# Late scatter of rows by source in a four-model GNN kernel: a ring of four row buffers instead of three, and other shares of the scatter for the stages that carry it

## The chip, the cores and the metric

The kernel runs on one core of a Trainium2 chip. The metric is the device time of one execution in microseconds, lower is better. Times of single runs and one profiled execution are given below. The engines are TensorE (PE in the rows, PEld for its weight loads), VectorE (DVE), ScalarE (ACT), GpSimd (POOL) and SyncE (SP, whose DMA issues stand as SPq).

## What is computed

The reference takes 6,250 nodes with 128 features each and 106,250 directed edges (source `src`, target `dst`) with 128 features each, and runs four graph layers one after the other, each of the form x = x + layer(relu(layernorm(x))):

```python
x = x + _L0_gnn_ref(h, edge_index, edge_attr_128, ...)   # sums of neighbours and of edge features by dst, then a small MLP
x = x + _L1_gnn_ref(h, edge_index, edge_weight1, ...)    # two transformer convolutions (softmax by dst), batch norm
x = x + _L2_gnn_ref(edge_index, h, edge_attr_128, ...)   # two attentions, one by src and one by dst, then an MLP
x = x + _L3_gnn_ref(h, edge_index, ...)                  # messages summed by src, then an MLP
```

Layers 0 and 1 and one attention of layer 2 need the edges sorted by target. The other attention of layer 2 and all of layer 3 need them sorted by source. The softmaxes and sums are over all edges that share a node, so the sorted order is what lets them be made as matrix products with one-hot matrices.

## The kernel before

**Sorting.** `order_edges` (the first stage, to about 1330 us) computes for every edge a place in the order by target and a place in the order by source. It computes a row for each edge, stores the part that belongs to the order by source untouched, in edge order, in the DRAM table `rows_by_edge`, and scatters the part for the order by target at once to `rows_by_dst` (line 639, one indirect DMA of 128 rows each). The places by source stay in SBUF as `pos_s`.

**The late scatter.** The rows by source are needed only from layer 2 on. Class `LateRows` (line 663) moves them later: it reads `rows_by_edge` in 166 chunks (`CHUNKS_IN`) of five columns (`EB`), so 5 x 128 rows of 260 floats, and writes each column with one indirect DMA to its places in `rows_by_src`. Everything it does is on GpSimd's queue: one load of 650 KB per chunk (line 696), then five scatters (line 686). `attach(ph, block, chunks)` puts the next `chunks` chunks into a stage as that stage's GpSimd program. These are stages in which GpSimd has nothing else to do:

- `l0_edges`, a `sum_pass` (line 918): sums by target of the edge rows. SP loads 232 groups `l_edges_x<-rows_by_dst` of 264 KB into four slots, DVE makes one-hot matrices (line 828) and adds the sums (line 876), PE multiplies (line 863).
- `comb`, `combine_sums` (line 1739).
- `enter`, `enter_layer_1` (line 1905).
- `mix0` and `mix1`, `mix_and_batchnorm` for the two convolutions (line 2259).

The counts stand in `LATE` (line 1543), in that order. The last count is only an upper limit: `attach` stops at chunk 166, so `mix1` does the 29 that are left. The stage that reaches chunk 166 also writes 98 scatters of padding rows (`late_zero`) and one of the rest (`late_rest`), with no loads between them.

Every stage is a `Phase` with one block for all engines, and its semaphores are cleared behind a barrier of all engines. So the next stage begins on every engine only when the slowest engine is through, and GpSimd's program ends only when all its scatters have landed (the waits on `gone` at its end).

**The ring.** Chunk n uses buffer n mod `RB`. `load(n)` waits, on GpSimd, until the five scatters that last read this buffer have landed (`gone[u]`). In the loop, the load that is made before chunk n's scatters is that of chunk n + `ahead`, with `ahead = RB - 1 = 2`. With three buffers chunk n + 2 goes into the buffer of chunk n - 1, whose scatters are the ones just issued:

```python
            ahead = self.RB - 1
            for n in range(first, min(first + ahead, last)):
                load(n)
            for n in range(first, last):
                u, turn = (n - first) % self.RB, (n - first) // self.RB
                if n + ahead < last:
                    load(n + ahead)
                pool.wait_ge(come[u], (turn + 1) * 16)
```

Of the kernel before, what the change touches and what calls it, by code (L numbers as in the profile page):

```python
# [40 lines left out]
EB = 5  # L41
RB = 4
CHUNKS_IN = COLS // EB
# [56 lines left out]
def rows_of(ap):  # L100

    return ap.rearrange("(o n) -> o n", o=1)
# [168 lines left out]
def order_edges(kit, ins):  # L271

    nc = kit.nc
    with Phase(kit, "edges") as ph:
# [29 lines left out]
        w_edge = ph.sb("w_edge", [P, 2 * D])  # L304
        row = [ph.sb(f"row{u}", [P, EB, ROW]) for u in range(RB)]
        attr_t = [ph.sb(f"attr_t{h}", [P, 3, P]) for h in range(2)]
# [13 lines left out]
        rest_gone, rest_stored, pads_gone = ph.sem("rest_gone"), ph.sem("rest_stored"), ph.sem("pads_gone")  # L320
        attr_in = [ph.sem(f"attr_in{u}") for u in range(RB)]
        turned, copied, made, filled = (ph.sem(n) for n in ("turned", "copied", "made", "filled"))
        gone = [ph.sem(f"gone{u}") for u in range(RB)]
        stored = [ph.sem(f"stored{u}") for u in range(RB)]
        x = ph.sb("x", [P, NT, D])
# [22 lines left out]
        def _(sp):  # L348
# [15 lines left out]
            def store(n):  # L364
                u = n % RB
                sp.wait_ge(filled, 2 * n + 2)
                sp.dma_start(kit.rows_by_edge[:, n * EB:(n + 1) * EB, :], row[u][:, :, SROW0:ROW]).then_inc(stored[u], 16)
# [295 lines left out]
class LateRows:  # L663


    RB = 3

    def __init__(self, kit):
        self.kit, self.next = kit, 0
# [1 line left out]
    def attach(self, ph, block, chunks):  # L671
        kit, nc = self.kit, self.kit.nc
        first, last = self.next, min(self.next + chunks, CHUNKS_IN)
        self.next = last
        if first == last:
            return
        row = [ph.sb(f"late_row{u}", [P, EB, SROW]) for u in range(self.RB)]
        if last == CHUNKS_IN:
            zero = ph.sb("late_zero", [P, SROW])
            rest = ph.sb("late_rest", [REST, SROW])  # L680
            zeroed, rest_in, pads_gone, rest_gone = (ph.sem(f"late_{n}") for n in ("zeroed", "rest_in", "pads_gone", "rest_gone"))
        come = [ph.sem(f"late_come{u}") for u in range(self.RB)]
        gone = [ph.sem(f"late_gone{u}") for u in range(self.RB)]

        def scatter(pool, src, index, done, skip=False):
            pool.indirect_dma_start(
                out=kit.rows_s[:, :], out_offset=bass.IndirectOffsetOnAxis(ap=index, axis=0), in_=src, in_offset=None,
                **(dict(bounds_check=SLOTS - 1, oob_is_err=False) if skip else {})).then_inc(done, 16)

        @block.gpsimd  # L690
        def _(pool):
            def load(n):
                u, turn = (n - first) % self.RB, (n - first) // self.RB
                if turn:
                    pool.wait_ge(gone[u], turn * EB * 16)
                pool.dma_start(row[u][:, :, :], kit.rows_by_edge[:, n * EB:(n + 1) * EB, :]).then_inc(come[u], 16)

            ahead = self.RB - 1
            for n in range(first, min(first + ahead, last)):
                load(n)  # L700
            for n in range(first, last):
                u, turn = (n - first) % self.RB, (n - first) // self.RB
                if n + ahead < last:
                    load(n + ahead)
                pool.wait_ge(come[u], (turn + 1) * 16)
                for c in range(EB):
                    scatter(pool, row[u][:, c, :], kit.pos_s[:, n * EB + c:n * EB + c + 1], gone[u])
            if last == CHUNKS_IN:
                pool.dma_start(rest[:, :], kit.rest_by_edge[:, :]).then_inc(rest_in, 16)
                pool.memset(zero[:, :], 0.0).then_inc(zeroed, 1)  # L710
                pool.wait_ge(zeroed, 1)
                pool.memset(zero[:, SROW - REC:SROW - REC + 1], -1.0).then_inc(zeroed, 1)
                pool.wait_ge(zeroed, 2)
                for c in range(PADS):
                    scatter(pool, zero[:, :], kit.pads_s[:, c:c + 1], pads_gone, skip=True)
                pool.wait_ge(rest_in, 16)
                scatter(pool, rest[:, :], kit.pos_s[0:REST, COLS:COLS + 1], rest_gone)
            for u in range(self.RB):
                n = len(range(first + u, last, self.RB))
                if n:  # L720
                    pool.wait_ge(gone[u], n * EB * 16)
            if last == CHUNKS_IN:
                pool.wait_ge(pads_gone, PADS * 16)
                pool.wait_ge(rest_gone, 16)
# [154 lines left out]
def sum_pass(kit, name, by_src, rows=None, table=None, own=None, hot_rows=None):  # L879
# [7 lines left out]
    with Phase(kit, name) as ph:  # L887
# [29 lines left out]
        if rows is not None:  # L917
            kit.late.attach(ph, block, LATE["edges"])

# [620 lines left out]


NORM_STEPS = 8
LATE = {"edges": 68, "comb": 11, "enter": 20, "mix": (38, 40)}


def node_pass(kit, name, loads, sources, weights, outputs, stores, scratch=(), wide=(), before=None, after=None,
# [181 lines left out]
def combine_sums(kit, ins, y):  # L1728

    nc, v = kit.nc, kit.nc.vector  # L1730
    with Phase(kit, "comb") as ph:
# [6 lines left out]
        block = ph.block()  # L1738
        kit.late.attach(ph, block, LATE["comb"])

# [59 lines left out]
class PairTables:  # L1800
# [16 lines left out]
    def load(self, sp):  # L1817
        ins, l = self.ins, self.l
        for k, n in enumerate(("q", "k", "v", "skip")):
            sp.dma_start(self.w[:, k * D:(k + 1) * D], ins[f"L1_gnn_W{n}"][l]).then_inc(self.w_in, 16)  # L1820
            sp.dma_start(self.b[:, k * D:(k + 1) * D], rows_of(ins[f"L1_gnn_b{n}"][l]).broadcast_to([P, D])).then_inc(self.w_in, 16)
        sp.dma_start(self.we[:, :], rows_of(ins["L1_gnn_We"][l, 0]).broadcast_to([P, D])).then_inc(self.w_in, 16)
# [59 lines left out]
def enter_layer_1(kit, ins, x1, skip, own, kv):  # L1882

    nc, v = kit.nc, kit.nc.vector
    with Phase(kit, "enter") as ph:
# [18 lines left out]
        block = ph.block()  # L1904
        kit.late.attach(ph, block, LATE["enter"])
        N = len(BUNCH)
# [322 lines left out]
def mix_and_batchnorm(kit, ins, l, skip, make_next):  # L2229
# [8 lines left out]
    with Phase(kit, f"mix{l}") as ph:  # L2238
# [19 lines left out]
        block = ph.block()  # L2258
        kit.late.attach(ph, block, LATE["mix"][l])
        acc = kit.acc[:, 0:NT, 0:H * (C + 2)].rearrange("p t (h x) -> p t h x", h=H)  # L2260
# [629 lines left out]
```

## Time and profile before

| | us |
|---|---|
| median of 3 runs | 12995.59 (12990.47 to 13003.08) |
| the profiled execution, its own time | 13006.17 |
| its span in the trace | 13004.1 |
| GpSimd busy in the span | 7714.8 (59%) |
| DVE busy | 8106.9 (62%) |
| PE busy | 7924.4 (61%) |

The mean granted TensorE clock was 0.816 of full speed. The profiled execution lies 10.6 us above the median. The profile calls an engine busy only while an instruction runs; on GpSimd that is the time in which it makes the descriptors of a DMA. A DMA's landing is seen in the waits of others. The stages follow each other, so a busy share of the whole span says little; the stages in question are cut out below by their start and end.

### The profile page before, as it was taken

To read this page: it belongs to the slowest core of one execution; us is meant where nothing else is said; L and a number is where in the kernel's file an instruction comes from. 1 tells how busy PE (TensorE), PEld (TensorE's weight loads), DVE (VectorE), ACT (ScalarE), POOL (GpSimd) and SP (SyncE) were. 2 spreads that over 40 slices of the span, in tenths; PEclk is the share of its full clock that TensorE was granted. 3 is DMA by queue.
4 is the path that set the end of the run, shared out by engine and by line. 5 is a ranking of instruction groups with operands and counts; after the bars stand their busy time and mean duration, and the time that the engine had idled before them with its cause. 6 is when DMAs were issued, how large, how long until landed. Compare 5 with 4: busy or idle time off the path is not lost. (4 is left out here: it accounts for less than half of the span.)

```text
span 13004.1 us, 197251 instructions
## 1 busy us (share of the span) xinstructions
PE 7924.4 (61%) x55829; PEld 5834.5 (45%) x55829; DVE 8106.9 (62%) x24665; ACT 4646.5 (36%) x11986; POOL 7714.8 (59%) x7609
## 2 busy tenths in 40 slices
PE   2666632444477762477731566655666669867767
PEld 1444532444355551355520455544444434455555
DVE  9710532222499986599962899978999957522221
ACT  1343101222166660477720334334444423323320
POOL 5777456777577765777746566645666500067760
PEclk7888865555699996799965898878999989888885
DMA  5999864333777775677765988876777721122132
GB/s 170 301 309 311 248 209 131 105 104 104 187 210 212 212 174 179 187 214 214 213 149 150 231 255 256 255 187 203 200 200 200 187 61 29 36 53 52 52 47 85
DMA packets 1997775, 2236.94 MB, mean 172 GB/s; under 512 B 331915, under 2 KB 1627296, under 8 KB 1996635
## 3 DMA queue, kind: packets, MB, share of 16 engines
q1 hardware_dynamic: 1631195, 1189.67, 31.5%
q0 software_dynamic: 365504, 1034.65, 29.8%
q8 instruction: 465, 7.62, 0.2%
q14 instruction: 611, 5.01, 0.1%
HBM read 1529.77 MB, written 696.92 MB: 171 GB/s over the span
## 5 line engine op out<-in xcount | busy, mean ns | idle before, releaser
L1500 POOL DMA_INDIRECT l_attend_rows<-pair_table,idx_d x1856 | 1940.3, 1045 | 630.3 <-issue 559.6
L744 POOL DMA_INDIRECT l_sum_gat<-l_hw,idx_s x928 | 905.5, 976 | 1299.4 <-DVEq L927 1013.7
L876 DVE TENSOR_TENSOR acc<-acc,bank 128x129 f32 x1392 | 403.4, 290 | 1996.3 <-PE bank L863 1801.6
L1500 POOL DMA_INDIRECT l_attend_sent_gat<-latent_table,idx_s x928 | 977.2, 1053 | 735.5 <-DVE l_attend_sent_prod L1208 393.3
L1500 POOL DMA_INDIRECT l_attend_recv_gat<-latent_table,idx_d x928 | 989.6, 1066 | 607.0 <-DVE l_attend_recv_prod L1208 357.2
L1415 ACT CAST l_attend_lines<-bank 128x512 bf16<-128x512 f32 x1856 | 1031.3, 580 | 178.0 <-PE bank L1362 83.4
L744 POOL DMA_INDIRECT l_neigh_x<-y,idx_d x928 | 889.1, 958 | 305.8 <-issue 281.3
L639 POOL DMA_INDIRECT rows_by_dst<-edges_row,edges_pos_d x830 | 829.1, 999 | 266.4 <-issue 241.0
L1359 PE MATMUL bank<-ident_bf,l_attend_hot 128*128 128x512 bf16 x1856 | 719.9, 388 | 351.5 <-ACT l_attend_lines L1415 350.6
L863 PE MATMUL bank<-l_neigh_x,l_neigh_oh 128*128 128x129 f32 x1856 | 477.8, 438 | 622.9 <-issue 609.8
L1362 PE MATMUL bank<-ident_bf,l_attend_line_bf 128*128 128x128 bf16 x7424 | 724.5, 221 | 0.0
L863 PEld LDWEIGHTS bank<-l_neigh_x,l_neigh_oh 128*128 128x128 f32 x1856 | 415.7, 329 | 677.8 <-issue 677.8
L1381 PE MATMUL bank<-l_attend_w,l_attend_oh 128*128 128x136 f32 x3712 | 552.2, 293 | 269.0 <-ACT l_attend_oh L1402 253.1
L1362 PEld LDWEIGHTS bank<-ident_bf,l_attend_line_bf 128*128 128x128 bf16 x7424 | 575.1, 98 | 225.2 <-issue 9.5
L1381 PEld LDWEIGHTS bank<-l_attend_w,l_attend_oh 128*128 128x128 f32 x3712 | 472.5, 194 | 334.1 <-ACT l_attend_oh L1402 318.2
L1381 PE MATMUL bank<-l_attend_recv_w,l_attend_recv_oh 128*128 128x130 f32 x1856 | 323.4, 328 | 471.7 <-DVE l_attend_recv_w L1281 367.1
L464 PE MATMUL bank<-edges_w_edge,edges_attr_t 128*128 128x256 f32 x1660 | 540.9, 488 | 50.8 <-ACT edges_attr_t L486 43.7
L1346 PE MATMUL bank<-l_attend_own,l_attend_hot 128*128 128x132 bf16 x5568 | 412.7, 224 | 254.8 <-DMA l_attend_own<-own_pair 214.7
L1381 PEld LDWEIGHTS bank<-l_attend_recv_w,l_attend_recv_oh 128*128 128x128 f32 x1856 | 278.0, 228 | 503.8 <-issue 503.8
L1338 PE MATMUL bank<-l_attend_recv_rows,ident 128*128 128x512 f32 x464 | 286.9, 703 | 336.0 <-DMA l_attend_recv_own<-own_latent 291.0
L464 PEld LDWEIGHTS bank<-edges_w_edge,edges_attr_t 128*128 128x128 f32 x1660 | 395.8, 248 | 170.5 <-ACT edges_attr_t L486 99.2
L1346 PEld LDWEIGHTS bank<-l_attend_own,l_attend_hot 128*128 128x128 bf16 x5568 | 352.2, 99 | 257.6 <-issue 252.4
(496 smaller groups left out, 23565.8 us busy)
## 6 DMA issues: line engine op xcount, KB each, us to landing
l_attend_hot<-one_hots_by_dst SPq DMA_DIRECT2D x464, 256.0 KB
l_attend_recv_rows<-rows_by_dst SPq DMA_DIRECT2D x232, 512.0 KB
l_attend_sent_rows<-rows_by_src SPq DMA_DIRECT2D x232, 512.0 KB
rows_by_edge<-edges_row SPq DMA_DIRECT2D x166, 650.0 KB
l_attend_own<-own_pair SPq DMA_DIRECT2D x928, 99.0 KB
states<-l_attend_state SPq DMA_DIRECT2D x464, 136.0 KB
l_edges_x<-rows_by_dst SPq DMA_DIRECT2D x232, 264.0 KB
one_hots_by_dst<-l_neigh_hot SPq DMA_DIRECT2D x232, 256.0 KB, 2.4
```

Source lines behind the costliest of these rows:

```text
L464: last = nc.tensor.matmul(b[:, (c % 2) * 2 * D:(c % 2 + 1) * 2 * D], attr_t[half][:, c, :], w_edge[:, :], start=True, stop=True)
L639: pool.indirect_dma_start(out=kit.rows_d[:, :], out_offset=bass.IndirectOffsetOnAxis(ap=index, axis=0), in_=src, in_offset=None, **(dict(b ...
L744: pool.indirect_dma_start(out=self.gat[u][:, c, 0:self.width], out_offset=None, in_=self.table, in_offset=bass.IndirectOffsetOnAxis(ap=sel ...
L863: last = kit.nc.tensor.matmul(bank[:, at:at + width], oh[:, c, :], x[:, c, :], start=c % K == 0, stop=c % K == K - 1)
L876: kit.nc.vector.tensor_tensor(into, into, kit.bank[g.u][:, k * width:(k + 1) * width], ALU.add).then_inc(added[g.u], 1)
L1338: nc.tensor.matmul(bank[:, :], kit.ident[:, :], rows[g % ROWS][:, :, 0:D], start=True, stop=False)
L1346: last = nc.tensor.matmul(into, hot[g % HOT][:, 1, c, :], own[g % OWN][:, c // K, k, :], start=layer == 1 and k == 0, stop=k == 2 and (lay ...
L1359: nc.tensor.matmul(bank[:, k * H * P:(k + 1) * H * P], hot[g % HOT][:, 0, c, :], kit.ident4_bf[:, 0:H, :], start=True, stop=False)
L1362: last = nc.tensor.matmul(bank[:, at:at + P], line_bf[g % 3][:, c, h:h + 1].broadcast_to([P, P]), kit.ident4_bf[:, 0, :], start=False, sto ...
L1381: last = nc.tensor.matmul(SUMS[:, at:at + W], oh[g % OH][:, c, :], w[g % 2][:, c, :], start=c % K == 0, stop=c % K == K - 1)
L1415: nc.scalar.copy(lines[g % 2][:, q * PER:(q + 1) * PER, :], MAX_BANK[n % 2][:, :].rearrange("p (c e) -> p c e", c=PER)).then_inc(copied, 1)
L1500: pool.indirect_dma_start(out=into[g % n][:, c, :], out_offset=None, in_=table, in_offset=bass.IndirectOffsetOnAxis(ap=index[:, g * G + c: ...
```

## The change

The ring gets a fourth buffer, the distance of the loads stays two chunks and is now a constant of its own, and the shares are set anew. The last stage still does chunks 137 to 165.

| stage | chunks before | chunks after |
|---|---|---|
| l0_edges | 68 | 66 |
| comb | 11 | 7 |
| enter | 20 | 24 |
| mix0 | 38 | 40 |
| mix1 | 29 (of at most 40) | 29 |

```diff
@@ -663,7 +663,10 @@
 class LateRows:
-    RB = 3
+    RB = 4
+    AHEAD = 2
@@ -695,13 +698,12 @@
-            ahead = self.RB - 1
-            for n in range(first, min(first + ahead, last)):
+            for n in range(first, min(first + self.AHEAD, last)):
                 load(n)
             for n in range(first, last):
                 u, turn = (n - first) % self.RB, (n - first) // self.RB
-                if n + ahead < last:
-                    load(n + ahead)
+                if n + self.AHEAD < last:
+                    load(n + self.AHEAD)
                 pool.wait_ge(come[u], (turn + 1) * 16)
@@ -1540,7 +1542,7 @@
-LATE = {"edges": 68, "comb": 11, "enter": 20, "mix": (38, 40)}
+LATE = {"edges": 66, "comb": 7, "enter": 24, "mix": (40, 29)}
```

## Rows read from the trace of the kernel before

**Rows 1.** Busy time by engine in stretches of the five stages.

A row is: stretch, its length, busy us (and instructions) of each engine, granted clock, DMA share, GB/s. The first two are l0_edges, then two of comb, two of enter, three of mix0, four of mix1.

```profile
1337.60:1800.00 462.40, 307.83 (x1856) 273.12 (x1856) 271.61 (x700) 70.59 (x464) 236.18 (x254) 0.85 0.87 260
1800.00:2026.90 226.90, 0.00 (x0) 0.00 (x0) 0.29 (x1) 0.00 (x0) 138.92 (x154) 0.50 0.44 147
2026.90:2062.00 35.10, 21.82 (x147) 19.38 (x147) 30.13 (x75) 7.29 (x13) 18.56 (x22) 0.89 0.76 243
2062.00:2131.80 69.80, 0.00 (x0) 0.00 (x0) 0.00 (x0) 0.00 (x0) 41.12 (x45) 0.50 0.40 135
3343.80:3505.50 161.70, 106.49 (x369) 62.38 (x369) 137.84 (x441) 31.30 (x65) 84.20 (x92) 0.81 0.86 263
3505.50:3551.25 45.75, 0.00 (x0) 0.00 (x0) 0.00 (x0) 0.00 (x0) 25.77 (x28) 0.50 0.40 133
4915.80:5055.00 139.20, 32.30 (x67) 14.78 (x68) 90.34 (x63) 9.05 (x9) 91.82 (x69) 0.60 0.45 145
5055.00:5173.30 118.30, 62.42 (x133) 28.40 (x131) 106.89 (x262) 6.12 (x11) 62.58 (x69) 0.84 0.80 248
5173.30:5311.40 138.10, 0.00 (x0) 0.00 (x0) 0.01 (x1) 0.00 (x0) 83.20 (x92) 0.50 0.43 146
6661.50:6765.00 103.50, 19.91 (x41) 8.88 (x42) 79.43 (x38) 7.57 (x6) 71.03 (x45) 0.59 0.46 151
6765.00:6913.50 148.50, 70.43 (x160) 38.20 (x158) 130.20 (x394) 16.82 (x40) 83.58 (x88) 0.69 0.83 261
6913.50:6975.00 61.50, 0.00 (x0) 0.00 (x0) 0.00 (x0) 0.00 (x0) 40.57 (x47) 0.50 0.44 149
6975.00:7112.10 137.10, 0.00 (x0) 0.00 (x0) 0.00 (x0) 0.00 (x0) 95.34 (x99) 0.50 0.26 95
```

**Rows 2.** Windows again, of a stretch of the first stage (order_edges).

```profile
600.00:900.00 300.00, 195.72 (x754) 144.82 (x753) 107.31 (x225) 118.28 (x340) 229.61 (x232) 0.84 0.99 306
```

**Rows 3.** Groups by line, GpSimd, l0_edges: 1344:1792 us, then 1801:2021.

A row is: line, engine, operation, names, count, busy us, mean ns, idle us before it and what ended it.

```profile
L686 POOL DMA_INDIRECT rows_by_src<-l_edges_late_row,pos_s x205 | 205.8, 1004 | 67.8 <-issue 62.7 <-DMA l_edges_late_row<-rows_by_edge 5.1
L696 POOL DMA_DIRECT2D l_edges_late_row<-rows_by_edge x41 | 23.4, 570 | 155.3 <-DMA rows_by_src<-l_edges_late_row,pos_s 149.7 <-issue 5.6
...
L686 POOL DMA_INDIRECT rows_by_src<-l_edges_late_row,pos_s x129 | 124.3, 963 | 39.4 <-issue 39.4
L696 POOL DMA_DIRECT2D l_edges_late_row<-rows_by_edge x24 | 13.7, 570 | 44.6 <-DMA rows_by_src<-l_edges_late_row,pos_s 40.5 <-issue 4.1
```

**Rows 4.** Groups by line, GpSimd's loads in comb, enter, mix0 and mix1.

```profile
L696 POOL DMA_DIRECT2D comb_late_row<-rows_by_edge x11 | 6.2, 570 | 22.2 <-DMA rows_by_src<-comb_late_row,pos_s 16.9 <-POOLq L233 5.2
...
L696 POOL DMA_DIRECT2D enter_late_row<-rows_by_edge x20 | 11.4, 570 | 84.2 <-DMA rows_by_src<-enter_late_row,pos_s 58.7 <-POOLq L233 25.6
...
L696 POOL DMA_DIRECT2D mix_late_row<-rows_by_edge x38 | 21.6, 570 | 166.8 <-DMA rows_by_src<-mix_late_row,pos_s 84.0 <-POOLq L233 78.7 <-issue 4.1
...
L696 POOL DMA_DIRECT2D mix_late_row<-rows_by_edge x29 | 16.7, 576 | 144.1 <-POOLq L233 77.2 <-DMA rows_by_src<-mix_late_row,pos_s 66.8
```

**Rows 5.** Timeline of GpSimd and DVE in mix0: start us, duration us, instruction.

```profile
4980.79 6.69 DVE L2380 TENSOR_TENSOR acc<-mix_r,mix_wb 128x6272 f32<-128x6272 f32 x1
...
4982.59 5.75 POOL L686 DMA_INDIRECT rows_by_src<-mix_late_row,pos_s  x1 [0.30 <-issue]
```

**Rows 6.** Timeline of GpSimd: first and last scatter of l0_edges, last of comb.

```profile
1344.90 1.03 POOL L686 DMA_INDIRECT rows_by_src<-l_edges_late_row,pos_s  x1 [5.13 <-DMA l_edges_late_row<-rows_by_edge]
...
2021.14 0.96 POOL L686 DMA_INDIRECT rows_by_src<-l_edges_late_row,pos_s  x1 [0.30 <-issue]
...
2122.86 0.96 POOL L686 DMA_INDIRECT rows_by_src<-comb_late_row,pos_s  x1 [0.30 <-issue]
```

**Rows 7.** DMA queues in 1345:1790 us (l0_edges): packets, MB, share of the 16 engines.

```profile
q1 hardware_dynamic: 120339, 61.63, 52.3%
q0 software_dynamic: 15686, 54.36, 34.8%
```

## The prediction

> **What bounds the kernel now.** The busy shares by engine settle nothing, since the stages follow one another. I read first the windows, cut at the start and end of the five stages that carry the late scatter [rows 1]. The reader should look at the second line of comb and of enter, the third of mix0, the last two of mix1 and the second of l0_edges: PE, DVE and ACT are at zero, and GpSimd alone works on, for 226.9, 69.8, 45.8, 138.1 and 61.5 + 137.1 us. So in all five stages GpSimd's program sets the end, and what a chunk costs there is worth its full price, until another engine becomes the last.
>
> Then I read the groups by line on GpSimd. A scatter takes 0.963 us with 0.305 before it in the quiet part of l0_edges and 1.004 with 0.306 before it in the part shared with the sums; a load takes 0.57 [rows 3]. What is left is the idle time before the loads: 190.2 us in l0_edges ended by the landing of `rows_by_src` scatters, and 9.7 more that the profile puts down to issue [rows 3]. That is `gone`: with three buffers a load waits for the five scatters issued just before it. The same wait is 16.9 us in comb, 58.7 in enter, 84.0 + 4.1 in mix0 and 66.8 in mix1 [rows 4].
>
> **What the fourth buffer removes.** Chunk n + 2 now goes into the buffer of chunk n - 2. Between that chunk's last scatter and the load stand a load and five scatters, 0.87 + 5 x 1.27 = 7.2 us. The mean wait it has to cover is 149.7 / 40 = 3.7 us in the shared part and 40.5 / 23 = 1.8 in the quiet part [rows 3], both counted from the same issue. So I take the wait as gone and leave 0.30 us, the gap between any two instructions. A chunk then costs 5 x 1.268 + 0.87 = 7.21 us quiet and 5 x 1.310 + 0.87 = 7.42 shared. The old periods come out of the same rows: (205.8 + 67.8 + 23.4 + 155.3) / 41 = 11.0 us shared, and 7.21 + 1.76 - 0.30 = 8.67 quiet. The distance of the loads stays two chunks; in time it shrinks from 22 to 15 us, against a first load that takes about 5 us until the first scatter can go [rows 6], so I cost that at nothing. If loads came to take more than 15 us, `come` would be the next wait.
>
> **Stage by stage.**
>
> l0_edges, GpSimd: the last scatter ends at 2022.1 [rows 6]. Less 199.9 of waits, plus 65 x 0.30 = 19.5, less two chunks (14.4), plus 5 because 24 more chunks run at the shared price (24 x 5 x 0.041): 1832. The next stage starts 4.8 us after the last scatter now [rows 1, 6], so 1837 against 2026.9 would be -190. But the sum pass was hidden behind that end by 227 us and now is not. Its own end is the next thing that is late, and it shares the DMA engines. The queues' shares [rows 7] give 0.523 x 462 = 242 us of all 16 engines for the sum pass and 0.348 x 11.0 = 3.84 us for a chunk, so 242 + 66 x 3.84 = 495 us together. At a share of 0.87, as now [rows 1], that ends at 1338 + 569 + 5 = 1912; at 0.99, as in the first stage [rows 2], at 1338 + 500 + 5 = 1843. A second way: 232 groups took 455 us (1345 to 1800) beside 41 chunks, so 455 = 232 p + 41 d. With p at its floor, DVE's 271.6 / 232 = 1.17 us [rows 1], d is 4.48 and the pass with 66 chunks beside it takes 567 us; with p at 1.5 (my choice of an upper value, no row shows the pass alone) d is 2.61 and it takes 520. Ends: 1917 and 1870, the middle 1893. I take 1890, within both bounds and near the second way, because it already contains the latency that keeps the share at 0.87. That is -137, with bounds -110 and -190.
>
> comb: -16.9 + 8 x 0.30 less four chunks of 7.21: -43. GpSimd ends then at about 2080, past the 2062 at which the others are through [rows 1], so the whole of it counts; its tail after the last scatter (8.0 us [rows 1, 6]) stays. Bounds -36 and -45.
>
> enter: -58.7 + 17 x 0.30 plus four chunks of 7.42: -24, end 3527. The engines' sum: 0.86 x 161.7 = 139 us now, of which 15 chunks are 58, leaves 81; with 24 chunks 173. At 0.99 that ends at 3524, at 0.87 at 3548. I take -18, between but nearer GpSimd's own sum. Bounds -3 and -24.
>
> mix0: -88.1 + 35 x 0.30 plus two chunks of 7.21: -63. Not all of it is to be had: in the first 70 us DVE runs operations of 6.7 us on whole tensors, and a scatter that takes 0.96 elsewhere takes 5.75 under a TENSOR_TENSOR with two inputs in SBUF [rows 5]. A wait of 1.76 that is removed there mostly lets GpSimd run into that hold sooner. Five waits lie there, so I give back 7: -56. Between 5055 and 5173 the share would be 0.80 - 0.39 (12 chunks of 3.84 in 118.3 us) + 3.84 / 7.42 = 0.93, which the first stage shows can be had. Bounds -40 and -63. The Trainium skill (GPSIMD Engine Reference, Key points) says that GpSimd shares its SBUF interfaces with VectorE and contends with DVE instructions that have two SBUF inputs; the trace agrees with 5.75 against 0.96 us, and by that rule the hold goes with DVE's time, not with the ring, which is the 7 us I give back.
>
> mix1: the same 29 chunks, -66.8 + 26 x 0.30 = -59, less 6 for the same hold: -53. From 6765 to 6913.5 the share would reach 0.83 - 0.39 + 0.52 = 0.96, so I take -50. The 98 padding scatters behind have no loads and don't change (95.3 us busy in 137.1 [rows 1]). The other engines are through at 6913.5, about where the chunks now end, and the padding covers them by 130 us. Bounds -29 and -59.
>
> The loads moved to other stages are in these sums (0.87 a chunk). SP issues nothing more or less. No wait is added to GpSimd's queue, and nothing else is queued on it in these stages. A shorter idle tail starts the next stage sooner after PE's granted clock fell to 0.50 [rows 1]; I cost this at nothing, since PE isn't last in any of these stages.
>
> Sum: -137 - 43 - 18 - 56 - 50 = -304. The profiled execution took 13006.2 us, so 12702; it lies 10.6 above the median of the runs, so the median comes to **12692**.
>
> **The rivals.**
>
> *The 16 DMA engines are the next bound.* Where other stages' work runs beside it, GpSimd's gain is given back by the transfers: the share stays at 0.87, the highest of the shared stretches [rows 1]. Then l0_edges ends at 1912 (-115), enter at 3548 (-3), a chunk in mix0's shared stretch takes 3.84 / (0.87 - 0.41) = 8.3 us and in mix1's 3.84 / (0.87 - 0.44) = 8.9, which costs 1.8 and 3.3 chunks by their ends, 13 and 24 us: -43 and -29. comb stays -43. Sum -233, **12763**. For it: 0.86 and 0.87 twice, in stages that differ. Against: 0.99 over 300 us with 232 scatters at 0.99 us each in it [rows 2], beside SP's stores and loads. [...]
>
> *All of it is to be had.* The share goes to 0.99 and the hold costs nothing: -184 - 43 - 24 - 63 - 59 = -373, **12623**.
>
> *The wait only changes its name.* The load of a chunk isn't there after 15 us, GpSimd waits for `come`, and the periods stay as they are. Then only the shares act: -2 and -4 chunks of 8.67 in l0_edges and comb, +4 and +2 in enter and mix0, which is zero: **12996**. Against: 5.1 us for the first load [rows 6].
>
> *The other side: GpSimd's queue starves SP's.* If the DMA engines serve a queue that is never empty first, the sum pass stands while chunks run. It decides when a chunk costs the pass its whole 7.4 us; now it costs 2.6 to 4.5. Then l0_edges ends at 1832 + 232 x 1.5 + 5 = 2185 (+158), enter at 3522 + 162 = 3684 (+133), mix0 118 us after 5248 (+55), mix1 -45, comb -10: +291, **13287**. Against it stands the first stage again, where both queues were full and both moved.
>
> **How the numbers follow.** Forecast 0.65, DMA engines 0.20, all of it 0.08, renamed wait 0.04, starvation 0.03. A measurement of this kernel can tell about 0.2%, 26 us, from no change. All sums of the first three cases are beyond that: faster 0.93, same 0.04 (the renamed wait), slower 0.03. The range: all bounds of the forecast together give -218 to -381, but they won't fall to one side together; 12630 to 12790 takes in the case of the DMA engines with 27 us beyond it, and nearly the case of all of it.
>
> **What would show it.** In the profile after: GpSimd's idle before the late loads is 0.30 each and not ended by `rows_by_src`; chunks follow at 7.2 us in quiet stretches and 7.4 to 7.6 in shared ones; l0_edges lasts about 552 us, DVE and GpSimd in it end within 60 us of each other, with DVE last; its DMA share is 0.90 or more; comb lasts 62 us, enter 189, mix0 340, and mix1 400 to the start of the next stage. Scatters of 5 to 7 us in mix0 and mix1 remain, in the same number. A sum pass that ends later than 1917, an idle time before scatters that is ended by the load, or a chunk of 9 us and more in the shared stretches would make it wrong.

## The result, and the profile after

| | before | after |
|---|---|---|
| median beside each other, us | 12999.33 (12990.47 to 13006.41) | 12621.44 (12607.39 to 12642.74) |
| profiled execution, its own time | 13006.17 | 12607.39 |
| its span | 13004.1 | 12605.4 |

The ratio is 0.9708, with a 95% interval of 0.9696 to 0.972: 378 us faster. The forecast was 12692, its range 12630 to 12790, so the time lies 9 us below the range, at the case "all of it is to be had" (12623). The direction and the mechanism held; the forecast gain was 71 us too small. The two profiled executions differ by 398.8 us, 21 more than the medians, because the one of before lay above its median and the one of after below (it is the fastest of the four). The stages below are compared in these two, so their differences add up to some 20 us more than the medians show.

A stage's length is counted from SyncE's first load of that stage to the first instruction of the next (a load of SyncE, or a memset of VectorE where that comes earlier). In us:

| stage | before | after | difference | forecast |
|---|---|---|---|---|
| l0_edges | 689.3 | 497.4 | -191.9 | -137 |
| comb | 104.9 | 58.8 | -46.1 | -43 |
| enter | 207.5 | 179.4 | -28.1 | -18 |
| mix0 | 395.6 | 330.5 | -65.1 | -56 |
| mix1 | 450.0 | 387.5 | -62.5 | -50 |
| the five | | | -393.7 | -304 |

The stages between them moved by 3.5 us at most. A second profile of the changed kernel gives -389.4 for the five.

The groups by line of GpSimd after, cut to l0_edges, comb, enter, mix0 and mix1 in turn; columns as in [rows 3, 4]:

```profile
L689 POOL DMA_INDIRECT rows_by_src<-l_edges_late_row,pos_s x330 | 333.4, 1010 | 105.3 <-issue 100.1 <-DMA l_edges_late_row<-rows_by_edge 5.1
L699 POOL DMA_DIRECT2D l_edges_late_row<-rows_by_edge x66 | 38.1, 578 | 21.1 <-POOLq L233 21.0
...
L699 POOL DMA_DIRECT2D comb_late_row<-rows_by_edge x7 | 4.0, 572 | 20.7 <-POOLq L233 20.7
...
L699 POOL DMA_DIRECT2D enter_late_row<-rows_by_edge x24 | 13.8, 576 | 26.9 <-POOLq L233 26.8
...
L689 POOL DMA_INDIRECT rows_by_src<-mix_late_row,pos_s x200 | 233.4, 1167 | 66.2 <-issue 60.3 <-DMA mix_late_row<-rows_by_edge 5.6 <-DMA rows_by_src<-mix_late_row,pos_s 0.3
L699 POOL DMA_DIRECT2D mix_late_row<-rows_by_edge x40 | 23.0, 576 | 78.6 <-POOLq L233 78.6
...
L689 POOL DMA_INDIRECT rows_by_src<-mix_late_row,pos_s x145 | 181.5, 1251 | 48.9 <-issue 43.8 <-DMA mix_late_row<-rows_by_edge 5.1
L699 POOL DMA_DIRECT2D mix_late_row<-rows_by_edge x29 | 16.7, 576 | 77.8 <-POOLq L233 77.7
```

The idle time before the loads that the landing of `rows_by_src` ended (190.2 us in l0_edges, 16.9, 58.7, 84.0 and 66.8 in the others [rows 3, 4]) is gone. All that is left before loads is the one wait at each stage's start (POOLq L233, there before too). The scatters wait for a load 5 us per stage, for the first one. So no wait took the old one's place. The loads show almost no idle time at all: 0.1 us over 65 loads. I had left 0.30 us before each.

The windows after: three stretches of l0_edges and comb, two of enter, three of mix0, three of mix1; columns as in [rows 1]:

```profile
1335.30:1832.70 497.40, 321.86 (x1856) 289.79 (x1857) 275.13 (x701) 70.53 (x464) 371.33 (x396) 0.81 0.97 304
1832.70:1865.00 32.30, 21.70 (x147) 19.41 (x147) 26.78 (x66) 7.29 (x13) 22.52 (x26) 0.91 0.87 274
1865.00:1891.50 26.50, 0.14 (x2) 0.00 (x0) 3.63 (x11) 0.00 (x0) 15.80 (x17) 0.52 0.43 143
...
3100.00:3260.00 160.00, 106.07 (x369) 61.19 (x369) 136.72 (x441) 31.56 (x65) 122.48 (x135) 0.81 1.03 323
3260.00:3279.35 19.35, 0.00 (x0) 0.00 (x0) 0.00 (x0) 0.00 (x0) 9.38 (x10) 0.50 0.37 122
...
4643.60:4787.00 143.40, 31.28 (x63) 14.24 (x64) 89.18 (x59) 9.05 (x9) 116.00 (x88) 0.58 0.51 169
4787.00:4904.70 117.70, 68.65 (x137) 30.07 (x135) 107.45 (x267) 6.12 (x11) 92.10 (x101) 0.79 1.01 308
4904.70:4974.10 69.40, 0.00 (x0) 0.00 (x0) 0.06 (x2) 0.00 (x0) 48.23 (x53) 0.50 0.52 172
...
6324.60:6426.00 101.40, 18.06 (x33) 8.00 (x34) 79.65 (x38) 7.01 (x6) 83.30 (x53) 0.57 0.53 172
6426.00:6577.00 151.00, 70.32 (x167) 37.90 (x165) 131.01 (x394) 17.38 (x41) 118.23 (x127) 0.73 0.94 304
6577.00:6712.10 135.10, 0.00 (x0) 0.00 (x0) 0.03 (x1) 0.00 (x0) 93.93 (x97) 0.50 0.28 98
```

l0_edges has no stretch with GpSimd alone any more: one line covers the whole stage. In the shared stretches the DMA share rose from 0.87, 0.86, 0.80 and 0.83 [rows 1] to 0.97, 1.03, 1.01 and 0.94. The 0.87 of before was not a limit of the DMA engines; it was GpSimd standing still for a third of each chunk's period (155.3 us in 41 chunks of 11.0 [rows 3]).

The timeline of GpSimd, VectorE and SyncE's queue at the end of l0_edges (start us, duration us, instruction, idle before it):

```profile
1811.31 1.12 POOL L689 DMA_INDIRECT rows_by_src<-l_edges_late_row,pos_s  x1 [0.30 <-issue]
...
1831.08 0.72 DVE L878 TENSOR_TENSOR acc<-acc,bank 128x129 f32 x2 [0.21 <-DVE acc L878]
...
1832.67 0.35 SPq L1745 DMA_DIRECT2D comb_b<-in_L_gnn_b  x1
```

GpSimd's last scatter ends at 1812.4. The sum pass ends last, as forecast, but 19 us later and not 58: at 1831.8, where I had 1890. The stage began 2.3 us earlier than before, so counted from its start the forecast of that end was 56 us too late.

### The profile page after: what moved, and what is told of

It reads as the page before. It is cut to its first block and busy times, and to the rows that moved or that the text cites. A ratio compares the mean times of both kernels' runs of the same rounds, so it can differ in the third digit from the quotient of the medians.

```text
span 12605.4 us, 197256 instructions
## 1 busy us (share of the span) xinstructions
PE 7955.9 (63%) x55829; PEld 5863.7 (47%) x55829; DVE 8117.0 (64%) x24665; ACT 4645.9 (37%) x11986; POOL 7740.6 (61%) x7609
## 5 line engine op out<-in xcount | busy, mean ns | idle before, releaser
L689 POOL DMA_INDIRECT rows_by_src<-mix_late_row,pos_s x345 | 414.8, 1202 | 115.2 <-issue 104.1
L962 PE MATMUL bank<-l_sum_gat,neg_ident 128*128 128x512 f32 x464 | 294.3, 719 | 283.0 <-DMA l_sum_gat<-l_hw,idx_s 259.3
```

The costliest lines, as they stand in the source:

```text
L689: pool.indirect_dma_start(out=kit.rows_s[:, :], out_offset=bass.IndirectOffsetOnAxis(ap=index, axis=0), in_=src, in_offset=None, **(dict(b ...
```

## The experiments

### Which part of the change does it

**Old shares, new ring.**

```diff
-LATE = {"edges": 66, "comb": 7, "enter": 24, "mix": (40, 29)}
+LATE = {"edges": 68, "comb": 11, "enter": 20, "mix": (38, 40)}
```

> Ring of four with loads two chunks ahead, but the old shares 68, 11, 20, 38, 29. Theory A (the ring does it all; in these stages what a chunk costs is 6.9 us wherever GpSimd is last, and little in l0_edges where the sum pass is last): l0_edges +3 us against the changed kernel, comb +28, enter -14 (its own work ends there at about 3260), mix0 -14, so about +3 in all: 12615 to 12635, ratio to before 0.970 to 0.972. Rival B (the new shares bring a part of their own, some 50 us or more): 12670 or more.

Measured: 12612.34 (12603.15 to 12626.95), before beside it 12999.99, ratio 0.9701 (0.9685 to 0.9717). The ring brings all of the gain. Against the changed kernel, l0_edges is 15.8 us longer (expected 3), comb 29.0 longer, enter 16.5 shorter, mix0 15.0 shorter. The whole lies 3 us below the expected range. The new shares move time between stages and bring nothing that a measurement can tell.

**New shares, old ring.**

```diff
-    RB = 4
+    RB = 3
     AHEAD = 2
```

> New shares 66, 7, 24, 40, 29 on the old ring of three. Theory A: -17 in l0_edges, -35 in comb, +35 in enter, +17 in mix0, no change in all: 12980 to 13010, ratio 0.998 to 1.001. Rival B: 50 us or more faster than before.

Measured: 13009.64, ratio 1.0006 (0.9996 to 1.0015). The shares alone do nothing.

**Four buffers, loads three ahead.** The fourth buffer is there, but chunk n + 3 goes into the buffer of chunk n - 1, just issued.

```diff
     RB = 4
-    AHEAD = 2
+    AHEAD = 3
```

> Ring of four, loads three chunks ahead, new shares: the load goes again into the buffer of the chunk scattered just before. Theory A (what counts is the distance in time between a buffer's last scatter and its next load, not the number of buffers): the waits of 1.8 us quiet and 3 to 4 us shared come back, 12970 to 13010. Rival C (a fourth buffer helps by itself, by more slack in the queue): at most half of the gain is lost, under 12810.

Measured: 13002.95, ratio 1.0002 (0.9992 to 1.0011). The group of the loads in l0_edges, 1345:2010 us:

```profile
L699 POOL DMA_DIRECT2D l_edges_late_row<-rows_by_edge x66 | 37.7, 572 | 210.7 <-DMA rows_by_src<-l_edges_late_row,pos_s 181.3 <-POOLq L233 21.0 <-issue 8.4
```

The wait for `rows_by_src` is back with 181.3 us. The buffer by itself is worth nothing.

**Three buffers, loads one ahead.** Chunk n + 1 goes into the buffer of chunk n - 2: the same distance behind the scatters as in the change, with one buffer less.

```diff
-    RB = 4
-    AHEAD = 2
+    RB = 3
+    AHEAD = 1
```

> Ring of three, loads one chunk ahead, new shares: a buffer's last scatter and its next load are again a chunk apart, but a load has only one chunk, some 7 us, until it is needed. Theory A: the waits on landed scatters stay away, and a load mostly lands within 7 us (5 us for the first of a stage), so GpSimd waits under 0.4 us a chunk for loads: 12615 to 12670. Rival D (the lead of two chunks is needed under shared DMA engines): 1 us and more a chunk, 12740 or more.

Measured: 12620.99 (12617.35 to 12631.58), ratio 0.9713 (0.9697 to 0.9729), the changed kernel's time. Its groups in l0_edges, 1338:1832 us:

```profile
L689 POOL DMA_INDIRECT rows_by_src<-l_edges_late_row,pos_s x330 | 334.1, 1012 | 105.6 <-issue 99.8 <-DMA l_edges_late_row<-rows_by_edge 5.8
L699 POOL DMA_DIRECT2D l_edges_late_row<-rows_by_edge x66 | 38.3, 581 | 21.1 <-POOLq L233 21.0
```

One chunk of lead (7 us) is enough here, where the first load of a stage keeps the scatters waiting for about 5: waits for loads are 5.8 us in l0_edges against 5.1. So what decides is RB less the lead: how many chunks lie between a buffer's last scatter and its next load. At 1 the kernel takes 13000, with three buffers or four; at 2 it takes 12621, with three buffers or four. Larger distances were not tried; at 2 no wait for `rows_by_src` is left that one could remove.

### Why l0_edges was 55 us shorter than forecast

My 1890 rested on a pace p of the sum pass alone between 1.17 and 1.5 us a group, which no row showed, and hence a cost d of a chunk to the pass of 4.5 to 2.6 us. Theory L was that a load or scatter takes a fixed, small piece of latency from the pass; theory S that the pass and the chunks share the DMA engines.

**No chunks in l0_edges**; mix1 does them instead.

```diff
-LATE = {"edges": 66, "comb": 7, "enter": 24, "mix": (40, 29)}
+LATE = {"edges": 0, "comb": 7, "enter": 24, "mix": (40, 95)}
```

> No late chunk in l0_edges, its 66 chunks go to mix1 (95 there). It shows the sum pass alone. Theory L (fixed pace of the pass and fixed cost of a chunk: 455 = 232 p + 41 d before and 487 = 232 p + 66 d after give p 1.73 and d 1.3 us): l0_edges lasts 405 to 420 us. Theory S (the DMA engines are full after the change, share 0.97, and were not before; the pass alone is much faster, near DVE's floor of 1.2 to 1.5 us a group): 290 to 360 us, with a DMA share well below 0.97. mix1 grows by 66 x 6.91 = 456 us in both.

Measured, in one execution: 12951.0; l0_edges lasts 383.4 us, mix1 456.8 longer than in the changed kernel. A window of l0_edges, and its last add:

```profile
1345.00:1700.00 355.00, 262.92 (x1782) 223.00 (x1781) 246.17 (x662) 67.30 (x442) 0.00 (x0) 0.97 0.69 170
```
```profile
1716.04 0.72 DVE L878 TENSOR_TENSOR acc<-acc,bank 128x129 f32 x2 [0.21 <-DVE acc L878]
```

From 1343, the pass's first matmul, to 1716.8 are 374 us for 232 groups: p = 1.61 us, above my upper value. The measured length lies between the ranges of both theories, so neither pace was right. With p = 1.61, the equation of the forecast, 455 = 232p + 41d [rows 1], gives d = 2.0. The 457 us in mix1 are 66 chunks of 6.92: a chunk with quiet surroundings costs 6.9 and not 7.21.

**Half of the chunks there.**

```diff
-LATE = {"edges": 66, "comb": 7, "enter": 24, "mix": (40, 29)}
+LATE = {"edges": 33, "comb": 7, "enter": 24, "mix": (40, 62)}
```

> 33 chunks in l0_edges, the other 33 go to mix1. Theory L: l0_edges lasts 405 + 33 x 1.3 + 10 = 450 to 465 us. Theory S: while the chunks run (33 x 7.1 = 234 us) the pass makes about 112 groups at 2.1 us, the other 120 at its own pace alone (1.2 to 1.5), so 385 to 425 us.

Measured, in one execution: 12789.22; l0_edges lasts 445.3 us, again between the ranges of the theories (385 to 425 and 450 to 465), so (445.3 - 383.4) / 33 = 1.9 us a chunk, and (497.4 - 383.4) / 66 = 1.7 in the changed kernel. Two windows of this stage, with chunks and after the last one (its last scatter lies at 1578):

```profile
1345.00:1500.00 155.00, 101.33 (x582) 90.66 (x583) 83.49 (x212) 21.60 (x142) 122.41 (x129) 0.81 0.98 306
...
1600.00:1700.00 100.00, 75.43 (x500) 64.91 (x501) 70.21 (x189) 19.12 (x126) 0.00 (x0) 0.95 0.69 169
```

At 8 matmuls a group, the first line is 72.8 groups, 2.13 us each, and the second 62.5 groups, 1.60 each. A chunk's period there is about 7.1 us, so it costs the pass (2.13 - 1.60) / 2.13 x 7.1 = 1.8 us: the same number from inside one execution. In the second line the DMA share is 0.69. Most of what a chunk moves fits into the 0.31 that the pass leaves idle, at 3.84 us of all engines for a chunk [rows 7]. In the first line the share is 0.98, with half of the changed kernel's chunks: wherever chunks run beside the pass, the engines are nearly full. The waits of VectorE say the same. Its one-hot matrices need the loaded group; here are their groups by line in edges0 (1345:1700) and in the two windows above:

```profile
L830 DVE TENSOR_TENSOR l_edges_oh<-node_of_col,l_edges_x 128x512 f32<-128x512 f32 x220 | 150.6, 684 | 3.3 <-DMA l_edges_x<-rows_by_dst 2.7 <-issue 0.5
...
L830 DVE TENSOR_TENSOR l_edges_oh<-node_of_col,l_edges_x 128x512 f32<-128x512 f32 x73 | 50.4, 692 | 31.5 <-DMA l_edges_x<-rows_by_dst 31.1 <-issue 0.2
...
L830 DVE TENSOR_TENSOR l_edges_oh<-node_of_col,l_edges_x 128x512 f32<-128x512 f32 x63 | 43.1, 684 | 1.1 <-DMA l_edges_x<-rows_by_dst 0.8 <-issue 0.2
```

With chunks beside it the pass waits 31.1 / 72.8 = 0.43 us a group for its own loads, and that is most of the 0.53 by which a group is dearer. Without them it waits 0.01.

**Three chunks more there**, taken from mix0.

```diff
-LATE = {"edges": 66, "comb": 7, "enter": 24, "mix": (40, 29)}
+LATE = {"edges": 69, "comb": 7, "enter": 24, "mix": (37, 29)}
```

> Three chunks moved from mix0 to l0_edges (69, 7, 24, 37, 29). Theory S: l0_edges is bound by the DMA engines, a chunk costs 3.8 us of them there, and 6.9 of GpSimd's time in mix0: +11.5 - 20.7 = -9 us against the changed kernel, 12600 to 12620. Theory L: +4 - 21 = -17, 12590 to 12610. If GpSimd were the last in l0_edges: no change.

Measured: 12603.44 (12595.01 to 12626.56), ratio 0.9695 (0.9682 to 0.9708). This lies in the ranges of both theories. l0_edges is 11.2 us longer, near theory S's 11.5, mix0 23.8 shorter. The window of l0_edges, the last scatter and the last add:

```profile
1345.00:1830.00 485.00, 318.24 (x1800) 286.85 (x1800) 259.30 (x668) 68.20 (x448) 380.53 (x410) 0.81 1.00 311
```
```profile
1830.95 1.37 POOL L689 DMA_INDIRECT rows_by_src<-l_edges_late_row,pos_s  x1 [0.30 <-issue]
...
1844.16 0.73 DVE L878 TENSOR_TENSOR acc<-acc,bank 128x129 f32 x2 [0.21 <-DVE acc L878]
```

GpSimd and the sum pass end 13 us apart and the share is 1.00: the stage is nearly balanced, and full. The three chunks cost 3.7 us each, twice the 1.7 to 1.9 of the first 66 and about the 3.84 that a chunk takes of the engines. Single profiles of l0_edges with 66 chunks differ by 9 us, though (494.7 with three buffers, 497.4, 503.5 in a second profile of the changed kernel). With 68 chunks (the run with the old shares) it lasts 513.2, longer than with 69 (508.6 here, 506.4 with three buffers). So the price of a chunk beyond 66 is not measured: from the mean of the three profiles, 498.5, these runs give between 2.6 and 7.4 us.

### Fewer, larger loads

**Chunks of seven columns**, three buffers, lead of one; the shares are 357, 35, 119, 175 and 144 columns, against 330, 35, 120, 200 and 145 in the changed kernel.

```diff
+    LB = 7
+    CHUNKS = -(-COLS // 7)
...
+            def width(n):
+                return min(self.LB, COLS - n * self.LB)
...
-                for c in range(EB):
+                for c in range(width(n)):
```

> Chunks of seven columns instead of five on a ring of three with loads one chunk ahead, so 119 loads instead of 166; shares 51, 5, 17, 25, 21 (357, 35, 119, 175 and 144 columns). A load costs GpSimd 0.58 us whatever its size, if that holds for 910 KB: comb, enter, mix0 and mix1 save 32 loads, 18 us; 25 columns fewer in mix0 save 32 us, the 27 more in l0_edges cost 21 us of DMA time there; the first load of each stage takes about 1 us longer. Together about -25 against the changed kernel: 12580 to 12610. If a load's cost goes with its bytes, -10 at most.

Measured: 12611.98 (12602.24 to 12620.66), ratio 0.9696 (0.9683 to 0.9709), 2 us above the expected range and no faster than the changed kernel. The loads in l0_edges in the view of one tile (min, median and max ns, then the first and last start in us):

```profile
L704 POOL DMA_DIRECT2D l_edges_late_row<-rows_by_edge x51: 565/582/612, 1336.3 to 1818.4; - x51
```

A load of 910 KB costs GpSimd 0.58 us like one of 650, so fewer loads save their issue time: enter is 5.1 us shorter and mix0 36.6 for 25 columns less. But l0_edges is 41 us longer for 27 columns more; 5.4 chunks at 3.84 would be 21. The gain elsewhere is given back there. VectorE's one-hot matrices in 1345:1800, in this run and in the changed kernel, show where the time went:

```profile
L835 DVE TENSOR_TENSOR l_edges_oh<-node_of_col,l_edges_x 128x512 f32<-128x512 f32 x196 | 134.9, 688 | 122.8 <-DMA l_edges_x<-rows_by_dst 122.0
...
L830 DVE TENSOR_TENSOR l_edges_oh<-node_of_col,l_edges_x 128x512 f32<-128x512 f32 x214 | 147.7, 690 | 78.5 <-DMA l_edges_x<-rows_by_dst 76.7 <-issue 0.5
```

The pass waits 122.0 us for its loads instead of 76.7. The DMA share in this window is 0.98 (306 GB/s) against 1.00 (314), and behind GpSimd's last scatter the pass runs on alone for 37 us instead of 19. Why the engines moved less was not settled.

### The changed kernel again, and the smallest version

> The changed kernel itself, beside the next one on the same chip: 12605 to 12640, ratio 0.970 to 0.972.

Measured: 12621.77 (12611.02 to 12628.01), ratio 0.9708 (0.9695 to 0.9721).

**Three buffers, lead of one, 69 chunks in l0_edges.**

```diff
-    RB = 4
-    AHEAD = 2
+    RB = 3
+    AHEAD = 1
...
-LATE = {"edges": 66, "comb": 7, "enter": 24, "mix": (40, 29)}
+LATE = {"edges": 69, "comb": 7, "enter": 24, "mix": (37, 29)}
```

> The least edit that should have all of the gain: ring of three as before, loads one chunk ahead, shares 69, 7, 24, 37, 29. If in l0_edges both GpSimd and the DMA engines are full, three chunks cost about 11 us there and save 21 in mix0: 5 to 15 us under the changed kernel beside it, 12595 to 12620. If the shorter lead costs anything where the DMA engines are full, it is no faster than the changed kernel.

Measured: 12607.12 (12602.57 to 12614.17), ratio 0.9699 (0.9686 to 0.9712), on the same chip as the changed kernel's 12621.77: 15 us or 0.12% below it. That is less than the 0.2% named in the prediction, so I count the two as equal in time. It saves a buffer of 650 KB. The shorter lead may cost a little in mix1, which lasts 392.1 and 395.6 us in the two runs with five columns and a lead of one, and 386.8 to 387.7 in those with a lead of two. Its mean scatter takes 1276 and 1298 ns there instead of 1251, and the waits for loads are 6.9 and 7.4 us instead of 5.1. Whether the lead is the cause was not tested.

## Why the prediction was right in the mechanism and wrong in the size

Two steps of the prediction failed. The end of the sum pass in l0_edges was put at 1890, from a guessed pace, and came 56 us sooner. And a gap of 0.30 us was left before each load, where there is none. Together they are 81 of the 90 us by which the five stages came out shorter than forecast; with both put right the sum is 12611, against the measured 12621.

**The wait and its cause: right.** GpSimd set the end of all five stages, the wait was for the buffer just scattered, and it went without a successor. The two rivals that deny this are out: the wait did not change its name (5.1 us before scatters in l0_edges, 5.8 even with a lead of one), and no queue starved another (a chunk costs the sum pass 1.7 to 1.9 us, not 7.4).

**The 16 DMA engines as the next bound: its ceiling was wrong, its idea partly right.** The shares went to 0.94 to 1.03 instead of staying at 0.87, so the loss that this rival put on enter, mix0 and mix1 did not come. But in l0_edges the engines do slow the pass: the share is 0.98 to 1.00 wherever chunks run beside it, and the pass waits for its own loads there. It costs little because the engines had idle time to give before (0.87 in the shared stretch, 0.44 behind it). The Trainium skill (DMA: Bandwidth & Descriptors, Issuing engines are not separate DMA queues) says that DMAs run on the same 16 DMA engines and interleave, whichever engine started them. The runs agree: GpSimd's chunks make the loads that SyncE issues come later, 0.43 us a group.

**The term of l0_edges: mis-sized, 55 of the 90 us.** Both ways to the pass's end had a wrong number in them. The first divided the engines' work by a share of 0.87 or 0.99 and I chose near the low one; the share became 0.97. At 0.97 it gives 1338 + 495 / 0.97 + 5 = 1853. (The work was a little less too: 0.97 of 497.4 us are 482.) The second way took the pace alone between a busy floor of DVE (1.17) and a value of my own (1.5); measured is 1.61. The equation with 1.61 gives d = 2.0 and a pass of 374 + 66 x 2.0 = 506 us, so an end near 1345 + 506 = 1851. (The prediction added 567 and 520 to 1350, though its equation starts at 1345; 5 of the 56 us are that.) With the stage's start 2.3 us earlier, the 1831.8 is 1834 on this scale, so both ways would have come within 20 us. The mean of a floor that no run reached and a guess sat 56 us too high. GpSimd's own end was right: I had 1832, less 65 gaps of 0.30 is 1812.5, and 1812.4 was measured. That the tenths agree is luck, since the stage began 2.3 us earlier.

**The gap before loads: wrong, about 26 of the 90 us.** I left 0.30 us before each load "as between any two instructions". GpSimd's timeline after, in l0_edges:

```profile
1505.33 1.23 POOL L689 DMA_INDIRECT rows_by_src<-l_edges_late_row,pos_s  x1 [0.30 <-issue]
1506.57 0.57 POOL L699 DMA_DIRECT2D l_edges_late_row<-rows_by_edge  x1
1507.44 0.98 POOL L689 DMA_INDIRECT rows_by_src<-l_edges_late_row,pos_s  x1 [0.30 <-issue]
```

The gap stands before a scatter, never before a load: 1505.33 + 1.23 is 1506.56. Before the change the same could be seen, in mix1 at the load of the rest, which I had not read:

```profile
6971.28 0.96 POOL L686 DMA_INDIRECT rows_by_src<-mix_late_row,pos_s  x1 [0.30 <-issue]
6972.23 0.58 POOL L709 DMA_DIRECT2D mix_late_rest<-rest_by_edge  x1
```

So a quiet chunk is 5 x 1.268 + 0.57 = 6.91 us, not 7.21. Outside l0_edges, the gaps I had kept were 8 + 17 + 35 + 26 = 86 of 0.30. In l0_edges the gap changes GpSimd's end only, not the stage's.

**The discounts.** With 6.91 quiet and 7.1 shared, and no discount for the DMA share, the terms are: comb -16.9 - 4 x 6.9 = -44.5 (measured -46.1); enter -58.7 + 4 x 7.1 = -30.3 (-28.1); mix0 -88.1 + 2 x 6.91 + 7 = -67.3 (-65.1); mix1 -66.8 + 6 = -60.8 (-62.5). All within 2.3 us. In enter I had taken -18 instead of -24 for fear of the DMA engines, and 3 off mix1; both were unneeded. These sums are made after the fact.

**The hold under VectorE: right.** I gave back 7 us in mix0 and 6 in mix1. The mean scatter there rose from 1137 to 1167 ns (190, then 200 scatters) and from 1218 to 1251 (145): above 963 ns each, that is 33.1 to 40.8 us and 37.0 to 41.8, so 7.7 and 4.8. All of it lies in the scatters of over 2 us: 7 of them in mix0 before and 9 after, 6 and 9 in mix1; the others together stay within 0.4 us of what they were. "In the same number" was wrong for mix0, where 3 scatters took over 5 us before and 5 do after; in mix1 it is 5 both times. The Trainium skill (GPSIMD Engine Reference, Key points) names two-input DVE instructions as what GpSimd contends with; a timeline of GpSimd and DVE in mix0 after agrees:

```profile
4700.31 6.69 DVE L2379 TENSOR_TENSOR acc<-mix_out,mix_wb 128x6272 f32<-128x6272 f32 x1
4701.12 0.57 POOL L699 DMA_DIRECT2D mix_late_row<-rows_by_edge  x1
4701.99 5.87 POOL L689 DMA_INDIRECT rows_by_src<-mix_late_row,pos_s  x1 [0.30 <-issue]
4707.04 6.69 DVE L2380 TENSOR_REDUCE mix_beta<-acc 128x49 f32<-128x6272 f32 x1
4708.16 0.96 POOL L689 DMA_INDIRECT rows_by_src<-mix_late_row,pos_s  x1 [0.30 <-issue]
```

The scatter takes 5.87 us and ends 0.9 us behind the product with two inputs, as if it had begun with the product's end; under the reduction with one input the next takes 0.96. The load issued under the same product takes 0.57.

**The shares: right.** I costed them at nothing beyond their chunks' prices, and the two runs with one part each show it.

**The range** was too narrow on the good side. I called "all of it" 0.08 because every bound would have to fall to one side together. But the bounds were not independent: the gap stood in the terms of comb, enter, mix0 and mix1, and the DMA share bore on all but comb.

## What to carry to other kernels

In a ring of buffers that one queue both reads into and writes out of, look at the distance between a buffer's last write-out and its next load, which is the number of buffers less the lead. With a distance of one the queue here waited for its own last transfer each time, with three buffers and with four; shortening the lead did what a further buffer does. When the removal of a wait makes a hidden pass the last one, take that pass's pace from rows in which its own latency is contained, or from a run of it alone, and never from a mean with an engine's busy floor. And read the gap before each kind of instruction apart, since one kind's gap isn't another's.

## What the hardware showed unasked

- A plain DMA issued by GpSimd starts straight behind a scatter, with no gap, and costs 0.57 to 0.58 us for 650 and for 910 KB; an indirect one has 0.30 us before it each time.
- The sum pass alone takes 1.61 us a group with the DMA share at 0.69, PE busy 74% and DVE 69%. The loads do not bound it there (VectorE waits 2.7 us for them in 355), and TensorE waits for the one-hot matrices; that points at VectorE's own stream of work, which no run tested.
- The granted clock in l0_edges was 0.97 with the pass alone and 0.81 with chunks beside it, in edges33 0.81 and 0.95 within one stage. PE is busy 74 to 75% in the stretches without chunks and 65% in those with them. The idle time of PE ends with a one-hot matrix in both (80.8 of 92.1 us in edges0, 89.8 of 90.9 in edges33), so the clock is at most a small part of why the pass slows.
- The seven-column run's 27 columns in l0_edges cost 41 us where the engines' time gives 21. The pass waited longer for its loads, at a slightly lower DMA share; the cause of the lower share has no explanation here. Loads issued from another engine's queue were not tried.
